# Order of the weight loads of an attention layer, and a hold on the queue of the next layers' loads

### What does this kernel compute?

```python
# layer 0 attention, 16 heads in 8 groups of 2, head size 128
ln = _ln(_layernorm(x))
q  = _ln(fp8_linear(ln, wq));  qx = _ln(fp8_linear(ln, wqx))      # queries, by group
k  = _ln(fp8_linear(ln, wk));  v  = fp8_linear(ln, wv)
kx, vx = split(ctx @ w_kv_x.T); kx = _ln(kx)                      # 64 context rows
cat = [softmax(q k / sqrt(d)) v, softmax(qx kx / sqrt(d)) vx]
x = x + (fp8(cat / smooth) @ wproj.T) * scale
# layer 0 ffn: 8 experts, top 2, and one shared (w1, w3, w2)
x = x + moe(_layernorm(x))
# layer 1 attention: 16 heads of 16 over the context, int8 fake quantization per row of wq and wp
x = x + attention1(_layernorm(x))
# layer 1 ffn: adapters chosen by a gate
x = x + adapters(_layernorm(x))
```

### Which lines change?

The load of query group 3 is requested right behind groups 1 and 2. Group 4 and the output weights are requested behind the context keys' power instead of behind the second half of the keys' power, and the wait for the context value weights is gone from GpSimd. Groups 5 to 7 follow the keys' power. SyncE waits for the last query weights before it goes on to the later layers' loads.

```diff
@@ sync @@
         sp.wait_ge(w_v0_in, 16)
         context_in(1, w_vx_in)
 
+        sp.wait_ge(w_q_in[G - 1], 16)
+
@@ gpsimd @@
         keys_or_values_in(1, 0, w_v0_in)
         keys_or_values_in(1, 1, w_v1_in)
-        for g in range(1, 3):
+        for g in range(1, 4):
             queries_in(g)
         keys_power(0)
         queries_power(0)
         power(kx_var[:], kx_rstd[:], kx_var_ready, 1, kx_rstd_ready)
+        queries_in(4)
+        output_in()
         keys_power(1)
-
-        pool.wait_ge(w_vx_in, 32)
-        queries_in(3)
-        output_in()
-        for g in range(4, G):
+        for g in range(5, G):
             queries_in(g)
```

### What does the profiler show before the change?

How to read it: one execution, slowest core, us unless ns; L and a number is a source line. 1 busy time by engine, 2 the same in 40 slices (tenths; PEclk the granted TensorE clock), 3 DMA queues, 4 the chain that set the end, 5 groups by cost and what they waited for, 6 DMA issues and landing times.

```text
span 191.9 us, 3521 instructions; the slowest of 8 cores (188.3 to 191.9 us)
## 1 busy us (share of the span) xinstructions
PE 162.8 (85%) x1096; PEld 142.7 (74%) x1096; DVE 140.0 (73%) x526; ACT 109.8 (57%) x334; POOL 53.5 (28%) x87
## 2 busy tenths in 40 slices
PE   4989879999999990029999999899999999888870
PEld 4966667699999990018999998798899987586660
DVE  2999889759898800089999989956798857588461
ACT  3385658598988810046878698754455573451310
POOL 7704427737616100034170800002013202000500
PEclk9999999999999997555999999999999999999998
DMA  4999709899899999800000000000000000000001
GB/s 91 288 315 312 277 12 188 106 152 198 249 370 313 337 347 212 99 8 0 3 0 2 3 0 0 2 3 0 2 0 3 0 0 3 0 0 3 0 2 56
DMA packets 6343, 18.99 MB, mean 99 GB/s; under 512 B 1772, under 2 KB 3380, under 8 KB 5812
## 3 DMA queue, kind: packets, MB, share of 16 engines
q0 software_dynamic: 2016, 10.75, 22.8%
q1 hardware_dynamic: 4308, 8.01, 14.7%
HBM read 20.59 MB, written 0.26 MB: 109 GB/s over the span
## 4 chain that ended last, share of the span: by engine, by line
PE 38%; DVE 19%; DMA 15%; ACT 11%; SPq 10%; issue 4%; POOL 2%; DVEq 0%; ACTq 0%; POOLq 0%
DMA late_bk<-in_a_bk 13%; SPq L1119 8%; PE ps L1777 7%; PE ps L1792 4%; ACT a_p L372 3%; PE ps L735 2%; PE ps L859 2%; PE ps L832 2%; ACT a_px L374 2%; PE ps L1828 2%; PE ps L765 2%; DMA x<-in_x 2%; PE ps L872 1%; DVE a_k_stats L525 1%; PE ps L1846 1%
## 5 line engine op out<-in xcount | busy, mean ns | idle before, releaser
L832 PE MATMUL ps<-work 128*128 128x256 f32 x64 | 21.2, 414 | 14.2 <-ACT a_px L374 13.1
L372 ACT ACTIVATE a_p<-ps,a_top 128x256 f32<-128x256 f32 x32 | 15.4, 481 | 27.1 <-DVE a_top L630 26.9
L231 POOL TENSOR_TENSOR a_q_rstd<-a_q_var,minus_half 128x8 f32<-128x8 f32 x8 | 13.3, 1658 | 47.7 <-DVE a_q_var L529 47.7
L832 PEld LDWEIGHTS ps<-work 128*128 128x128 f32 x64 | 10.2, 200 | 14.6 <-issue 13.3
L58 PE MATMUL ps<-ident 128*128 128x128 f32 x120 | 17.0, 298 | 2.6 <-POOL ident L256 2.6
L859 PE MATMUL ps<-a_pT,work 128*128 128x256 f32 x64 | 18.3, 410 | 0.4 <-ACT a_pxT L381 0.4
L58 PEld LDWEIGHTS ps<-ident 128*128 128x128 f32 x120 | 16.2, 214 | 3.1 <-POOL ident L256 2.6
L1169 POOL TENSOR_TENSOR late_rstd<-late_mv,minus_half 128x1 f32<-128x1 f32 x6 | 3.5, 586 | 52.4 <-DVE late_mv L1430 52.4
L735 PE MATMUL ps<-w_q,xs_parts 128*128 128x256 f32 x128 | 17.5, 289 | 0.1
L1777 PE MATMUL ps<-w_q,xs_parts 128*128 128x256 f32 x100 | 17.0, 295 | 0.3 <-issue 0.3
L735 PEld LDWEIGHTS ps<-w_q,xs_parts 128*128 128x128 f32 x128 | 15.9, 190 | 1.3 <-issue 0.8
(11 more groups left out here) (240 smaller groups left out, 417.4 us busy)
## 6 DMA issues: line engine op xcount, KB each, us to landing
w_q<-in_w_q POOLq DMA_DIRECT2D x8, 512.0 KB, 17.7
late_up<-in_up SPq DMA_DIRECT2D x1, 2304.0 KB, 23.1
w_q<-in_up POOLq DMA_DIRECT2D x1, 2304.0 KB, 15.5
a_w_kv<-in_w_kv POOLq DMA_DIRECT2D x4, 512.0 KB, 11.1
a_w_kvx<-in_w_kvx SPq DMA_DIRECT2D x4, 512.0 KB, 8.1
a_w_out<-in_w_out POOLq DMA_DIRECT2D x1, 2048.0 KB, 19.3
late_down<-in_down SPq DMA_DIRECT2D x1, 1152.0 KB, 26.6
late_w_kv<-in_a_wkv SPq DMA_DIRECT2D x1, 512.0 KB, 34.7
```

What stands on the lines that cost most here:

```text
L231: nc.gpsimd.tensor_tensor(out, var, minus_half[0:rows, 0:columns], ALU.pow).then_inc(ready, 1)
L372: nc.scalar.activation(p[:, s, t], ps_s[:, t, 0:S], ACT.Exp, bias=top[:, s, t, 0:1], accum_out=total[:, s, t, 0:1])
L832: nc.tensor.matmul(ps_s[:, t, 0:S], qT[:, g % 2, 0, rows], kT[:, g, :], start=True, stop=True)
```

### How long did it take before?

| | |
|---|---|
| time, median of 3 | 193.81 us (193.62 to 210.01) |
| profiled execution | 193.62 us; span 191.9 us on the slowest core (188.3 to 191.9) |
| busy share | PE 85%, DVE 73%, ACT 57%, POOL 28% |
| issue of `w_q` groups 1 and 2 | 7.4 us |
| issue of `w_q` group 3, `w_out`, groups 4 to 7 | 29.0, 29.6, 30.1 to 32.3 us |
| last matmul that waits on the context weights | 37.5 us |
| issue of `late_up`, `late_down` (SyncE) | 39.1, 39.6 us |
| issue of the seven `a1_in` loads (SyncE) | 40.3 to 56.8 us |
| issue of the second copy of `up` (GpSimd) | 62.7 us |

### What was expected?

DMA engines were taken to bind where the change acts; VectorE's stall shrinks from 14.8 to about 8 us, shifting what follows by 7 us: 193.8 - 7 = 187 us, range 181 to 192 us.

### What happened to the run time?

Faster: a run takes 1.6% less time than it did.

The changed kernel takes 191.0 us against 193.7 us, a ratio of 0.984 (95% interval 0.981 to 0.987): 2.7 us gained where 6.8 were predicted. One execution of each kernel was slow (210.0 and 201.2 us), and the ratio compares fast ones only.

A forecast was written before the change was run, and what follows sets the result against it.

The forecast's parts named there:

- What binds the stretch: DMA engines bind; VectorE stalls from 67.2 to 82.0 us, 14.8 us, for the second layer's attention weights, last in sync queue.
- The hole at 24 to 29 us gets filled: DMA engines, 3% busy there, get earlier query and output loads, filling most of 5 us; output weights land near 43 us.
- The experts' loads in by about 61 us: Sync queue, started near 47 us, runs at about 320 GB/s; experts' loads are in by about 61 us, 5 us earlier.
- The hold put at almost nothing: Sync queue starts near 47 us instead of 38.1, but it moved only some 0.5 MB until 50 us anyway.
- Layer 1's weights 14 us behind the experts': Second layer's weights need some 9 us of engine time, share with the 7 us up copy, and land near 75 us.
- One core for all: The prediction gave a single course for stall, loads and time, 187.0 us, with no spread between cores.
- The half-clock stretch stays: TensorE's work at half clock after VectorE's stall, until about 91 us before, stays; what lies behind the stall shifts 7 us.
- The strongest way to the other side: Hold leaves engines idle or on one slow queue past 52 us; kernel 199 us; slower by over 2% given 0.07.

### Why the prediction missed the size: the order gains 13 us, and the hold gives 10 back

The main cause: the change is two parts that work against each other. With the new order of the query and output weights alone, without the wait on SyncE (the hold), the kernel took 180.6 us (ratio to the kernel before 0.934, 0.929 to 0.939); with the hold added, which is the change, 191.0 us (0.984); with the hold alone, in the old order, 197.2 us (1.018). The prediction was 187.0 us.

- **What binds the stretch: right.** VectorE stands still until layer 1's attention weights are in, last in SyncE's queue. On the slowest core, 4, it resumed at 82.0 us before the change and at 79.55 us after it; on the same core with the order alone it resumed at 68.3 us, after a wait of 0.8 us.
- **The hole at 24 to 29 us gets filled: right.** 11 GB/s became 251 on core 4. The output weights landed at 43.1 us, forecast near 43, and group 7's were forecast near 47 us; SyncE, which waits for them, issued its first held load at 47.3 us.
- **The experts' loads in by about 61 us: the step of the sum that failed.** The down weights, the last of them, landed at 65.2 us on the slowest core. The forecast let the queue run at 320 GB/s from the release on; in fact the engines moved 49 GB/s from 47 to 51 us and 266 from 51 to 56. The rest of the sum then held: the 4.2 us went through, to layer 1's weights (79.6 us for 75) and to the time (191.0 us for 187.0).
- **The hold put at almost nothing, because SyncE's queue "moved only some 0.5 MB until 50 us anyway": wrong, and why so much of the gain is lost.** The queue had moved even less, 0.01 MB from 38 to 50 us on core 4, but that was in the old order, in which GpSimd's slow output weights landed only at 48.9 us. In the new order without the hold they landed at 40.8 us (issued 22.5, 18.3 us), and the engines were free for SyncE's queue some 8 us sooner: it moved 1.88 MB by 51 us on core 4, with the hold 0.20 MB. The missing 1.68 MB are about 5 us by an estimate at 320 GB/s. The hold cancelled most of the room that the order had made.
- **Layer 1's weights 14 us behind the experts', 9 us of their own and the rest by sharing with a second copy of the up weights: right on the slowest core, not elsewhere.** GpSimd requests that copy (2304 KB) at 63 us. On the slowest core layer 1's weights came 14.4 us behind the down weights; on the four other late cores (down weights at 63.5 to 65.4 us) 12.1 to 14.3 us, on the three quick ones (59.6 to 62.6 us) 7.8 to 9.0 us, without paying for the copy. The sharing is not one of bytes spread over all loads: on core 4 all of them but the last, of 1 KB, were in by 70.9 us, and that one came at 79.6; on the four others the load before it came at 67.8 to 71.8 us and it at 75.6 to 79.2. So a few us of lateness turn into up to 11. With the copy requested after layer 1's weights the changed kernel took 182.3 us, and the wait was at most 3.9 us on every core of the profiled execution. In that setting the hold costs 2 to 3 us (179.2 us without it), in the kernel as changed about 10. That the copy holds the last load back by its packets of about 18 KB, 0.9 us each, is read from packet counts; no run had smaller ones.
- **One core for all: missed.** The prediction followed the slowest core of before. After the change, three cores ended at 177.8 to 179.7 us, and the other five at 185.4 to 189.2.
- **The half-clock stretch stays: right for the slowest core.** TensorE ran out of work at 73.2 us and stood idle until 82.9 us; its granted clock is 0.5 (1.2 GHz) in three slices of 4.7 us from 76 us on, as before the change. With the order alone it is 0.9 or above in every slice.
- **The strongest way to the other side**, that the hold leaves the engines idle, layer 1's weights come at 87 us and the kernel takes 199 us, was named rightly in kind. With the hold alone, in the old order, they came at up to 86.2 us and the kernel took 197.2 us.

Partly settled: what the gap behind the hold is made of. On core 4 nothing moved from 47 to 48 us, between the last of group 7's data and the first of the held loads. From 48.0 to 49.5 us the queue shows 272 packets, all under 512 B, at a share of 9.8%: the two gate loads with nothing beside them. Large packets follow from 50 us. With the gate loads sent ahead of the hold the median was 187.9 us, but the executions spread from 182.3 to 191.1 us, and on one core nothing moved from 48.0 to 49.5 us.

Not settled: why some cores pass this stretch up to 6 us sooner than others. From 51 to 56 us after the change the pairs of cores 0 and 1, 2 and 3, 4 and 5, 6 and 7 moved 286 + 333, 196 + 385, 266 + 341 and 297 + 282 GB/s: each pair 579 to 619, though the cores lie between 196 and 385. Whether neighbours take rate from each other no run here tests.

### What carries over to other kernels?

When a change both frees a resource and delays its next user, price the delay against the new schedule, not against the old trace: a queue that moved next to nothing in a stretch may have been kept out by exactly what the change removes. Loads of many small rows that someone waits for should be through before a load of large rows on another queue starts: requesting the large one two steps of the attention later was worth 7 us here in the old order and 9 in the changed kernel. And run the parts of a compound change apart: the better kernel was the change without its second half.

### What did the runs show of the hardware that was not expected?

- Two queues that both had work got nearly equal numbers of packets over 4 us (279 and 278, 65 and 69, in the kernel before), which gave 0.99 MB to one and 0.01 MB to the other, and 1.20 MB and 0.10 MB. In another stretch the small packets passed more often, 427 beside 53.
- Packets of 32 bytes alone leave the engines nearly idle: 272 of them at a share of 9.8% over 1.5 us, in which 0.01 MB moved.
- The load of the output weights, float32 read and bf16 written, took 16.8 to 20.7 us from request to landing in all orders; the window from 29.0 to 36.3 us, which lies within it, shows 151 GB/s at a share of 1.00 after the change and 162 GB/s at 1.00 without the hold, against 364 GB/s for the up weights alone.
- Eight cores with the same program and loads differed by 11 us in one execution: the last small load landed at 75.6 to 79.6 us on five of them, beside the copy, and at 68.6 to 70.5 us on three. On core 4 that load of 1 KB landed 24.3 us after its request, 8.7 us behind the load before it.
